# The last stage's gate softmax: bias and accumulation on ScalarE in place of two VectorE operations

## The diff under test

Before, VectorE computed logits minus maximum into f_s, one ScalarE instruction took the exponential of both samples' 8 logits (128x16), and VectorE added the exponentials up. After it, VectorE's maximum is written negated, and ScalarE runs one instruction per sample (128x8), with the negated maximum as its bias and its accumulator writing the sum. The subtraction and the sum on VectorE go, and with each of them one yield per chain; the tile f_s goes too. The ORDER strings of TensorE, ScalarE, GpSimd and VectorE are all written anew, VectorE's 8 letters shorter (678 to 670), the others with the same number of letters; they differ from the old ones from the first stage on, not only in the last.

```diff
 ORDER = {
     "pe": (
-        "aaabbabaaccwbabbaacddacbaccbadcbaadbaabdcdbcdbaacbacbbdcdcadabbdcbdcadcaadabbddccacbbbaaddbdaccabaab"
+        "aaabbabaabwccababacdabdaccabcbadacabdabddbccdbacabcabbcddcaadbbdcbdcdcadaabbadccadcbababddbdaccbaaac"
...
-        "bccdcbbcabddadcadbaccdcddbbdbaacadccdcbbadbaaadcbcacbbbddadcbbccdcdddccdd"
+        "bccdcbbcabddadcdaccbadcddbbdaaabcdccdcbbadbaaacdbcacbbbddadcbccbdcdddccdd"
...
     "dve": (
...
-        "bbdbbbbbbadadddcaccbccccacacbbcbcadadbdadadaddbddbdbdcbbbcdcccddddcccccdcddddd"
+        "bbbbbadddadcacbcccacaccbcbabdadaadabddddcdbdbbbccdbcbcdcdddccccdcddddd"
     ),
 }
...
                     act.wait_ge(*C["fs_r"].at(1))
-                    f(ch.f_e[:], ch.f_s[:], ACT.Exp).then_inc(C["fe_r"].sem, 1)
+                    for b in range(GB):
+                        last = f(ch.f_e[:, b, :], ch.f_l[:, b, :], ACT.Exp, bias=ch.f_mx[:, b:b + 1],
+                                 accum_out=ch.f_sum[:, b:b + 1])
+                    last.then_inc(C["fe_r"].sem, 1)
...
-                    yield from st.then(v.tensor_reduce(ch.f_mx[:], ch.f_l[:], AX.X, ALU.max))
-                    v.tensor_tensor(ch.f_s[:], ch.f_l[:], bc(ch.f_mx[:], NE), ALU.subtract).then_inc(C["fs_r"].sem, 1)
+                    v.tensor_reduce(ch.f_mx[:], ch.f_l[:], AX.X, ALU.max, negate=True).then_inc(C["fs_r"].sem, 1)
                     yield
                     dve.wait_ge(*C["fe_r"].at(1))
-                    yield from st.then(v.tensor_reduce(ch.f_sum[:], ch.f_e[:], AX.X, ALU.add))
                     yield from st.then(v.reciprocal(ch.f_r[:], ch.f_sum[:]))
```

More of the change, by code:

```diff
@@ L109 @@
     "pe": (
-        "aaabbabaaccwbabbaacddacbaccbadcbaadbaabdcdbcdbaacbacbbdcdcadabbdcbdcadcaadabbddccacbbbaaddbdaccabaab"
-        "bcddccacbadcdbddccadcabddacdaabcdbbbcacdccbaddcabddaabcadbacbbdcbacdccbaddcbaddabcaaabdcbabcdbcaacca"
-        "aadbaadadaabbdabcbdbbabcacaacdcbabcaddcbddbdbbccabbadbddbcddcaadbcbcaacacdaddcdddacabbadbbdbcbcabbcb"
-        "baabbaabaababccbddccbadccddcacdabddccdbacbadcaccbccddbdabdcadadbcadbcbdcdacadbcadcdbabcdbccbadcaadda"
-        "bccdcbbcabddadcadbaccdcddbbdbaacadccdcbbadbaaadcbcacbbbddadcbbccdcdddccdd"
+        "aaabbabaabwccababacdabdaccabcbadacabdabddbccdbacabcabbcddcaadbbdcbdcdcadaabbadccadcbababddbdaccbaaac"
+        "bdbdccacbadcdbddaccdabcddacadbacdbbbcadcccbaddcabddabacaabdcbbbdcacdccbaddcbaddacabaadbcbabcdbcaacca"
+        "adbaadaddbaadbaababacbbabacdbbcaacddccbdaadbdccbbcdbcdbdababcacdbadadbdcaadcdabcbdccbbcaabcabdbadbcd"
+        "dbbaabaabbacbcbdbccdabccdadcabdccdbdcbcbdacddadccbadccddbcaddabcadbcabdccdbdaacadcdabcbdbccbadcaadda"
+        "bccdcbbcabddadcdaccbadcddbbdaaabcdccdcbbadbaaacdbcacbbbddadcbccbdcdddccdd"
     ),
     "act": (
[L117 to L120, removed]
+        "waabbaaacbacabbadcabaadcabbcwddcbbcabcbdwwdcdabaccdcdawddabbadcaabdbbccbbabacaddcacbdcacddbcddadacac"
+        "dbababdbccbacaccbdadbdcbacaddacbabdabdbcdbcaccacbdadbdcbdcadacaaabbdbdbccdcabaaaaddacdaaabcdabdababb"
+        "bbbccdbccbddcbccdbddcdcadcddddccbaaaabbabcbadabbbaacbbccdaccddabdcbacdddbaccaddabcbcabdcaadbadccbbac"
+        "bdadacdcbaccdbddbdbaacdcacdcbdbabdcabcacdbdcdbcddcd"
     ),
     "pool": (
-        "abcabdabaccbdcdaadbabcbadccdbadbccddabcdabcdaaabaacdcbbbbdaccddcdbcddacabbacbadbcdcdabcaadbababbccdd"
+        "abacbadcbcacdbddaababcbadccdbadbccddabcdabcdabaaaacdcbbbbdaccdddcabcdcabbadbcadbcdcdabcadababacbbcdd"
         "ccdd"
@@ L126 @@
     "dve": (
[L127 to L132, removed]
-        "bbdbbbbbbadadddcaccbccccacacbbcbcadadbdadadaddbddbdbdcbbbcdcccddddcccccdcddddd"
+        "aawabbwbawcwcbcwaawbaacbdwddbdacbaawcwcabdcdaababwddaabacwacacabbbabcbadbwddwabdabcbcbccbacwcbbddadc"
+        "ddcbcdcaacdaddcdabcadaabcdbbdadaacbaacabccbdddbcdbbaccadccacabadbdbdabdbccdcabccaaabacabbddbbbdcddac"
+        "cadcacacbadbddbdabdbccdacbccaabcaaadbdbcddbdbacbacaaacdcacaaadabdbabbdbaaadbddcbabbaabaacadabaccdcdd"
+        "babdccaccacabdddadbabcdaabbacbdddaacbadaabcbdacddbbbcdaabaaccabbabdbbbddccbcabdbababbbabbcacbccdbccc"
+        "adcbcbcdaddacbdacdbddccbdcbdcdcbdbcbdcdcdadddcadcaabcdcbcbbaaccddcddbcbabcddcddaaaadabcbccbcbdabdddc"
+        "bcaaaadcdbdbbcbcccdacadddaabcbdccccadbabaddddabcacbcbcdadcbadadabacdcbddabacbcbabadcaaadaaccccbbabbd"
+        "bbbbbadddadcacbcccacaccbcbabdadaadabddddcdbdbbbccdbcbcdcdddccccdcddddd"
     ),
@@ L321, in make_chain @@
             ch.x_mx, ch.x_sum, ch.x_rs = cb("x_mx", [128, HX]), cb("x_sum", [128, HX]), cb("x_rs", [128, HX])
-            ch.f_l, ch.f_s, ch.f_e, ch.f_g, ch.f_w0, ch.f_w = (
-                room[:, 1536 + i * GB * NE:1536 + (i + 1) * GB * NE].rearrange("p (b e) -> p b e", b=GB) for i in range(6))
+            ch.f_l, ch.f_e, ch.f_g, ch.f_w0, ch.f_w = (
+                room[:, 1536 + i * GB * NE:1536 + (i + 1) * GB * NE].rearrange("p (b e) -> p b e", b=GB) for i in range(5))
             ch.f_mx, ch.f_sum, ch.f_r = cb("f_mx", [128, GB]), cb("f_sum", [128, GB]), cb("f_r", [128, GB])
```

## The program it belongs to

```python
x = x + attention0(layernorm(x)); x = x + slot_cross_attention0(layernorm(x), ctx)
x = x + moe0(layernorm(x));       x = x + attention1(layernorm(x))
x = x + cross_attention1(layernorm(x), ctx)

def _L1_ffn_ref(inputs, gate_w, gate_b, expert_w, expert_b):   # x = x + this(layernorm(x))
    x = inputs.reshape(-1, d)
    gate_logits = jax.nn.softmax(x @ gate_w + gate_b, axis=-1)          # 8 experts
    weights = gate_logits * (gate_logits >= 0.1)
    wsum = jnp.sum(weights, axis=-1, keepdims=True)
    weights = weights / jnp.where(wsum == 0, 1, wsum)
    out = 0
    for e in range(8):
        out = out + weights[:, e:e + 1] * (x @ expert_w[e] + expert_b[e])
    return out
```

## Where the time went without the edit

| what | value |
|---|---|
| time, median of 3 runs (range) | 292.17 us (291.7 to 294.0) |
| time of the profiled execution | 291.39 us |
| span of the profiled execution, slowest core | 289.6 us |
| spans of all cores | 287.4 to 289.6 us |
| TensorE, matmul | 274.5 us busy, 95% |
| VectorE | 233.9 us busy, 81% |
| ScalarE | 194.1 us busy, 67% |
| chain that ended last | PE 65%, DVE 15%, ACT 8%, DMA 6%, SPq 4% |

### One profiled run, no edit

The page is one execution under the profiler, slowest core; times in us unless marked ns, Lnnn a source line. Parts: engine busy times, 40 slices in busy tenths (PEclk is TensorE's granted clock), DMA queues, the critical chain, the costliest instruction groups (busy, mean ns, idle before and its releaser), DMA issues.

```text
span 289.6 us, 5917 instructions; the slowest of 8 cores (287.4 to 289.6 us)
## 1 busy us (share of the span) xinstructions
PE 274.5 (95%) x1967; PEld 223.8 (77%) x1967; DVE 233.9 (81%) x922; ACT 194.1 (67%) x652; POOL 92.0 (32%) x132
## 2 busy tenths in 40 slices
PE   8999789899999999999999999999999999889994
PEld 4655445668989899999999999899889987556541
DVE  6875979897788898787778779987555599999986
ACT  2488899489888986845437000673699886767753
POOL 1544232565121201521717200412014323012534
PEclk9999799999999999999999999999999999999999
DMA  6996000000000000000000000000000000000011
GB/s 144 253 313 223 1 2 0 1 1 3 0 2 1 2 1 0 2 1 2 0 2 2 1 2 0 0 3 0 2 1 0 3 0 2 1 2 0 1 36 36
DMA packets 4229, 7.61 MB, mean 26 GB/s; under 512 B 479, under 2 KB 2971, under 8 KB 4072
## 3 DMA queue, kind: packets, MB, share of 16 engines
q1 hardware_dynamic: 3480, 6.02, 7.3%
q10 hardware_dynamic: 720, 1.23, 1.6%
HBM read 6.72 MB, written 0.52 MB: 25 GB/s over the span
## 4 chain that ended last, share of the span: by engine, by line
PE 65%; DVE 15%; ACT 8%; DMA 6%; SPq 4%; issue 2%; POOL 0%; DVEq 0%; ACTq 0%
PE PM L649 10%; PE PM L610 5%; PE PM L612 5%; PE PM L611 5%; DMA fb<-in_L_ffn_expert_b_dram 5%; PE PM L583 5%; PE PM L707 5%; PE PM L687 4%; PE PM L580 3%; PE PM L857 3%; PE PM L699 2%; SPq L406 2%; DVE xc L1701 2%; PE PM L516 2%; ACT b_p L926 2%; DVE b_p L1656 2%
## 5 line engine op out<-in xcount | busy, mean ns | idle before, releaser
L649 PE MATMUL PM<-wdn,m_h 128*128 128x128 f32 x256 | 31.7, 275 | 0.0
L649 PEld LDWEIGHTS PM<-wdn,m_h 128*128 128x128 f32 x256 | 30.2, 192 | 0.0
L1036 ACT ACTIVATE m_h<-PM 128x512 f32<-128x512 f32 x32 | 18.3, 597 | 15.3 <-PE PM L612 15.0
L1058 ACT ACTIVATE b_p<-PM,b_nm 128x128 f32<-128x128 f32 x64 | 22.8, 380 | 3.5 <-DVE b_nm L1565 3.4
L1253 POOL TENSOR_TENSOR m_h<-m_h 128x512 f32<-128x512 f32 x16 | 18.4, 1166 | 13.7 <-ACT m_h L1036 13.7
L583 PEld LDWEIGHTS PM<-m_h 77*128 77x128 f32 x144 | 20.3, 191 | 1.4
L583 PE MATMUL PM<-m_h 77*128 77x128 f32 x144 | 20.6, 274 | 0.0
L1538 DVE SCALAR_TENSOR_TENSOR xc<-PM,m_w,xc 128x128 f32<-128x128 f32 x56 | 18.3, 344 | 2.6 <-PE PM L649 2.0
L926 ACT ACTIVATE b_p<-PM,a_nm 128x128 f32<-128x128 f32 x64 | 18.2, 399 | 2.5 <-DVE a_nm L1405 2.4
L610 PE MATMUL PM<-b_xh,wup_h 128*128 128x256 f32 x64 | 19.6, 306 | 0.0
L1240 POOL TENSOR_TENSOR s_rs<-s_ve,mhalf 128x2 f32<-128x2 f32 x12 | 8.6, 714 | 33.6 <-DVE s_ve L1459 33.5
(11 more groups left out here) (308 smaller groups left out, 878.7 us busy)
## 6 DMA issues: line engine op xcount, KB each, us to landing
staging<-in_L_ffn_w_up_dram SPq DMA_DIRECT2D x2, 512.0 KB
wdn<-in_L_ffn_w_down_dram SPq DMA_DIRECT2D x1, 1024.0 KB
m_h<-in_x_dram SPq DMA_DIRECT2D x4, 128.0 KB, 4.8
staging<-in_L_attn_Wq_dram SPq DMA_DIRECT2D x1, 512.0 KB
wo<-in_L_attn_Wo_dram SPq DMA_DIRECT2D x1, 512.0 KB
fw<-in_L_ffn_expert_w_dram SPq DMA_DIRECT2D x1, 512.0 KB
b_p<-in_fused_dram ACTq DMA_DIRECT2D x1, 448.0 KB, 5.5
late<-in_late_dram SPq DMA_DIRECT2D x1, 408.0 KB
```

The lines of the kernel that those rows point to most:

```text
L649: last = mm(ch.PB[:, f, (e % 4) * 128:(e % 4) * 128 + 128], ch.m_h[:, 2 * e + k, b * T:b * T + T], wdn[:, 2 * e + k, :], start=(k == 0), s ...
L1036: f(ch.m_hj[:, j, :], ch.PB[:, j % 2, :], ACT.Relu).then_inc(B["relu_r"].sem, 1)
L1058: last = f(ch.b_p[:, j, :], ch.PB[:, h, i * T:i * T + T], ACT.Exp, bias=ch.b_nm[:, j:j + 1], accum_out=ch.b_sum[:, j:j + 1])
```

## A guess before measuring

TensorE was taken as the limit over most of the kernel, VectorE in stretches of the last 30 us. Gate 0.5 us gained, order strings nothing: 292.2 - 0.5 = 291.7 us, between 289.3 and 293.8 us.

## On the chip

The edit cost 0.55% of the run time.

The changed kernel takes 293.36 us (median of 12 runs, 292.17 to 295.91) where the kernel before takes 291.76 (12 runs beside it). The ratio is 1.0055, with a 95% interval of 1.0029 to 1.0080: a small loss, not a small gain. All ratios here leave out the executions in which a die ran at a lower granted clock (one of the 12 of before, 327.05 us), and they need not equal the quotient of the medians beside them, which are of all executions.

A forecast was written before the change was run, and what follows sets the result against it.

The forecast's parts named there:

- the new order strings ... I count them as nothing: All engines from the start: TensorE's 15 idle us bound any gain, its full stretches leave little to move; counted as nothing.
- The range of about 2 us: Spread given to the new order strings' effect over the whole kernel, around a middle of nothing.
- The gate's arithmetic: Last 30 us, per chain: VectorE loses 0.33 us; ScalarE's exponentials and accumulator reads take 0.85 us instead of 0.22.
- a gain of 0.66 us against a loss of 0.6: Two gates in VectorE-limited stretches: at most 0.66 us back if VectorE's time decides, 0.6 us slower if the dependence chain does.
- The strongest way to a slower end: Last stage: a chain's waiting piece placed ahead of another's ready one; TensorE gaps total 3.5 us, 295.7 us; chance 0.08.

The follow-up runs named there:

- four matmuls earlier: The changed kernel with TensorE's selection products (L778, L779) of chain b put back ahead of L505; ratio 1.0125 (1.0064 to 1.0185), 294.60 us beside 291.51.

## Review

### Why the prediction was wrong

The forecast was 291.7 us, a gain of 0.5 us, against a median of 292.2 before. Measured was 293.36 us beside 291.76, a ratio of 1.0055 (1.0029 to 1.0080). The time lies inside the stated range of 289.3 to 293.8 and within 1%, but on the other side of the kernel before.

**The main cause: the new order strings (the static order in which each engine takes the four groups of samples, called chains) in the first 120 us.** The new operations under the old order measured 0.9999 of before (0.9967 to 1.0030). The changed kernel with only the work of its first 120 us put back in the old order measured 1.0011 (0.9989 to 1.0033), in place of 1.0055. The old operations with only the new early order measured 1.0089 (1.0056 to 1.0121). The loss is made before the first gate runs. Counted in matmuls, the changed kernel loses about 0.5 us by 57 us of the run, 0.38 us up to 65, 0.60 us up to 115 and 0.19 us up to 150, and wins 0.35 us back in the last stage in the median of the cores (0.12 in the mean).

**The step that failed: "the new order strings ... I count them as nothing".** The argument was that TensorE leaves 15 idle us to be won and is full otherwise. That bounds a gain at most and says nothing about a loss. And idle time was not what moved: for the same 1967 matmuls TensorE's recorded busy time grew from 273.9 to 276.0 us (median of the cores), while its idle time fell from 14.5 to 13.5 us. The old operations with only the new early order have 276.8 us busy, the changed kernel with the old early order 273.9. The records of matmuls overlap, so small delays between starts are in the busy time, and a kernel that is 95% busy is not for that reason safe from a new order. The range of about 2 us for it was large enough; the middle of it was not at zero.

**One concrete part of that loss is traced, some 0.4 us.** At 58 us two VectorE instructions that normalise one chain's context take 783 and 791 ns where they took 283 and 278 ns, beside GpSimd's products into kbd, and TensorE waits 0.87 us. In the kernel before, the same products held up the normalisation behind these two (756 and 377 ns), and TensorE waited 0.62 us; after the change it waits 0.17 there. With these products moved one place later on GpSimd the two took 283 and 278 ns again. With TensorE's neighbouring matmuls moved instead they stayed at 781 and 794 ns. So GpSimd's instructions stretch VectorE's. The Trainium skill, "SBUF — State Buffer", section "SBUF: two separate sides", says that VectorE and GpSimd share a pair of ports under an exclusive lock, which VectorE needs for an operation in a 2-port mode or, against a GpSimd instruction that reads SBUF, with two SBUF inputs. These runs agree in that the stretch comes and goes with the GpSimd instructions; in which mode VectorE ran, no row shows. A second place agrees more closely: in the last stage of the kernel with the new gate under the old order, a small VectorE instruction took 735 to 742 ns on the six cores where GpSimd's started 8 to 12 ns ahead of it, and ended some 24 ns after GpSimd's; on the two cores where that lead was 5 or 6 ns it took 170 ns, and GpSimd's 757 in place of 722 to 724. At 58 us the recorded starts do not fit as simply: by the recorded spans VectorE's first one starts at 58.01 us and the product at 58.59, later than the 283 ns that it would have needed, and still it is stretched. Moving the products did not make the kernel faster (1.0090), as they then delayed GpSimd's next result and VectorE waited 1.60 us for it.

**The gate's arithmetic was near, its use was not.** Removing 165 and 166 ns of VectorE per chain was right. The two exponentials were taken to be at most as long as the old one, 216 ns, and took 299; with their accumulator reads they were put at 0.85 us per gate and the busy rows give 0.99 (two of 299 and two of 196 ns). Since each overlaps the next, the group lasts less: in the kernel with the old order, 0.58 us from its start to the end of the last activation and 0.67 us to the end of the last read, where the single exponential took 0.21. The prediction priced a gain of 0.66 us against a loss of 0.6, said that they nearly cancel, and then took half a microsecond as gained, on the ground that VectorE limits those stretches; its own two prices do not give that. Under the old order no gain came: VectorE waited 1.0 us for ScalarE in three of four gates, and the last 117 matmuls took 26.10 us on six cores in place of 25.62. Without the collision with GpSimd just told, which cost 0.42 us before and 0.57 on those six, it is 25.54 us for 25.20, an estimate from the core without it (25.54) and the length of the stretched instruction. So some 0.3 us of the loss is the longer ScalarE leg. With the new order strings for the work after 120 us those matmuls took 25.24 to 25.27 us in the median of the cores, a gain of 0.35 us. By the same estimate all of it is the collision, which does not occur in that order (584 to 591 ns before, 170 after), and the gate with the new late order is even. The gain did not come on three of the eight cores of the changed kernel, where TensorE's granted clock fell to half for 3.4 us at 259 us and the matmuls took 25.83 to 25.94 us. So the last stage brought at most 0.35 us, by another way than the forecast, and the stretches up to 150 us took 1.7 us away.

**The strongest way to a slower end was half right.** It named pieces that wait ahead of ready ones, but in the last stage and worth 3.5 us. The loss came in the early stages and was worth about 1.7 us, and of it only the waits at 58 us are traced to such a place.

**What stays open.** Between 65 and 115 us the changed kernel loses 0.60 us, the same in each of the four kernels that have the new order there, and no wait accounts for it: TensorE is idle for 0.55 us there, where it was 0.62 before, and busy for 49.7 us where it was 49.1. Which starts of matmuls are late was not found. The first 56 us cost about 0.5 us by the mean of five kernels against three, on a stretch whose spread over cores is larger; which instruction does it was not traced. Why VectorE's first instruction is stretched after the change and not before, although the neighbouring GpSimd instructions start at the same distance from it (0.58 us) in both, was not found. One difference stands beside it in the traces: in the three kernels with the stretch, VectorE has finished the input of the GpSimd instruction between (a chain's rstd) some 10 ns before GpSimd starts the instruction ahead of that, in the four without it, and with the products at their old place, 283 ns after. No run changed that alone. Nor was it found why the granted clock falls at 259 us in the new late order on some cores: from 250 to 258 us TensorE is busy for 7.02 to 7.17 us on the three cores of the changed kernel where it falls, and for 7.16 us on core 4, where it does not.

### What to carry to other kernels

When a diff changes a few operations and also a global static order, these are two changes: read the order's diff as the larger one and ask what it does where no operation changed. The idle time of the full engine says nothing of what a new order can lose: here the recorded busy time of the same matmuls grew by 2 us. Matmul counts against time, kernel beside kernel, show the stretch that loses to within 0.2 us in the middle of this kernel, where run times scatter by half a per cent; look at every core, as a median can hide a collision or a fall of the clock on some. Small operations taken off a busy engine need not pay: if what replaces them takes longer on another engine, the gap that they leave is a wait, as in three of the four gates here.

### What the runs showed of the hardware

- A VectorE tensor_scalar of 77x128 in SBUF takes 278 to 283 ns alone and 780 to 794 ns beside GpSimd's tensor_tensor: the long form stands in the three kernels (changed, new early order alone, four matmuls earlier) that have the new order behind 56 us and the products at their place, the short one in the five others. The next tensor_tensor of VectorE that reads PSUM, 128x512, kept its 675 to 692 ns beside the same products.
- An exponential over 8 elements per partition takes 299 ns with a bias and an accumulator and its read 196 ns, where one over 16 elements without either takes 216 ns. Two such pairs run in 0.67 us from start to end, less than the 0.99 us of their sum.
- The collision goes either way within nanoseconds: a GpSimd tensor_tensor (128x256) that starts 8 to 12 ns ahead of a VectorE tensor_scalar of 128x2 turns its 170 ns into 735 to 742 ns, and it ends some 24 ns after GpSimd's; with a lead of 5 or 6 ns VectorE keeps its 170 ns and GpSimd's goes from 722 to 757 ns.
- From 57 to 258 us of the run the time between two matmuls far apart is the same on all eight cores of a kernel within 0.2 us. The first 57 us differ by 1.4 to 4.2 us, and the last 117 matmuls by up to 1.4 us, through that collision and through falls of the granted clock to half for 3.4 us.
